# Decoder with routed experts: single scatters, deeper tile rings, head copies on ScalarE, input norms in three goes

**Trace summary.** The page is one execution under the profiler, slowest core; times in us unless marked ns, Lnnn a source line. Parts: engine busy times, 40 slices in busy tenths (PEclk is TensorE's granted clock), DMA queues, the critical chain, the costliest instruction groups (busy, mean ns, idle before and its releaser), DMA issues.

```text
span 509.4 us, 11540 instructions
## 1 busy us (share of the span) xinstructions
PE 421.4 (83%) x3061; PEld 357.4 (70%) x3061; DVE 316.7 (62%) x1042; ACT 294.6 (58%) x1026; POOL 292.3 (57%) x373
## 2 busy tenths in 40 slices
PE   3999999999999999998996969576887688676800
PEld 1788888888888888887885857465676577565600
DVE  6667778988898898889775873123224111068634
ACT  4486677777677777766664453457455455355500
POOL 3977675757766675675798764323324744145421
PEclk9999999999999999999997895799999999899965
DMA  8898000000000000000000000333344445643520
GB/s 253 311 399 268 1 7 6 1 7 6 2 7 7 7 1 6 6 2 7 16 24 29 23 27 25 108 83 107 97 126 138 153 138 132 208 126 97 142 83 26
DMA packets 31619, 40.94 MB, mean 80 GB/s; under 512 B 4035, under 2 KB 20453, under 8 KB 31557
## 3 DMA queue, kind: packets, MB, share of 16 engines
q1 hardware_dynamic: 28864, 34.87, 22.7%
q0 software_dynamic: 2496, 5.25, 2.8%
q10 hardware_dynamic: 196, 0.08, 0.1%
HBM read 24.84 MB, written 15.34 MB: 79 GB/s over the span
## 4 chain that ended last, share of the span: by engine, by line
PE 64%; DVE 10%; DMA 8%; issue 5%; POOL 4%; ACT 3%; DVEq 2%; SPq 1%; ACTq 1%; POOLq 0%
PE ps L1178 12%; PE ps L1186 7%; DMA x_in<-x_slots 6%; PE ps L1342 6%; PE ps L1254 6%; PE ps L1198 6%; PE ps L1242 5%; PE ps L1152 5%; PE ps L1129 4%; PE ps L1131 4%; PE ps L1130 4%; PE ps L1232 1%; ACT probs L526 1%; DVEq L912 1%; PE ps L1302 1%
## 5 line engine op out<-in xcount | busy, mean ns | idle before, releaser
L658 POOL DMA_INDIRECT y_tokens<-y_out,y_to x46 | 45.3, 985 | 88.2 <-DVE y_out L913 87.0
L526 ACT ACTIVATE probs<-ps,negmax 128x128 f32<-128x128 f32 x256 | 90.6, 380 | 6.9 <-DVE negmax L775 6.9
L492 ACT ACTIVATE g_sb<-ps,vec_cols 128x128 f32<-128x128 f32 x184 | 65.6, 367 | 42.2 <-PE ps L1242 38.7
L533 ACT ACTIVATE probsT<-ps 128x512 f32<-128x512 f32 x64 | 38.3, 598 | 79.1 <-PE ps L1186 79.1
L1178 PE MATMUL ps<-rotT 64*128 64x128 f32 x512 | 75.8, 290 | 0.6 <-ACT rotT L538 0.5
L1178 PEld LDWEIGHTS ps<-rotT 64*128 64x128 f32 x512 | 63.4, 192 | 14.2 <-issue 7.8
L1254 PE MATMUL ps<-w_sb,g_sb 128*128 x368 | 70.3, 301 | 0.6 <-issue 0.4
L643 POOL TENSOR_TENSOR probs<-probs,rden 128x512 f32<-128x512 f32 x64 | 66.5, 1040 | 3.0 <-DVE rden L780 3.0
L638 POOL TENSOR_TENSOR rot<-rope_cos,rope_sin 128x256 f32<-128x256 f32 x64 | 46.6, 728 | 29.8 <-DVE rope_sin L770 29.5
L912 DVE TENSOR_TENSOR y_to<-x_in,routes 128x1 uint32<-128x1 f32 x46 | 8.1, 175 | 88.0 <-PE ps L1254 84.2
L1242 PE MATMUL ps<-xT,w_in 128*128 128x128 f32 x368 | 59.0, 285 | 1.0 <-ACT g_sb L492 1.0
(11 more groups left out here) (142 smaller groups left out, 838.9 us busy)
## 6 DMA issues: line engine op xcount, KB each, us to landing
w_in<-in_L_ffn_w_dram SPq DMA_DIRECT2D x46, 256.0 KB, 2.8
x_slots<-zeros SPq DMA_DIRECT2D x8, 748.0 KB, 10.2
x_in<-x_slots SPq DMA_DIRECT2D x46, 68.0 KB, 1.9
x_slots<-zeros SPq DMA_DIRECT2D x8, 340.0 KB, 12.1
w_sb<-in_L_attn_w_qkv_dram SPq DMA_DIRECT2D x6, 256.0 KB, 4.5
ctx_in<-in_ctx_dram SPq DMA_DIRECT2D x16, 64.0 KB, 1.9
y_pair<-y_tokens SPq DMA_DIRECT2D x2, 512.0 KB, 5.8
x_all<-in_x_dram SPq DMA_DIRECT2D x1, 896.0 KB, 8.0
```

Source lines behind the costliest of these rows:

```text
L492: ins = act.activation(g_sb[:, u % 2, f, :], h_ps[which][:, j * SLOTS:(j + 1) * SLOTS], ACT.Gelu, bias=vec_cols[:, bass.ds(e * FT + (2 + f ...
L526: e = act.activation(probs[:, t, h, :], score_ps[t % 2][:, h * N:(h + 1) * N], ACT.Exp, bias=negmax[:, t, h:h + 1], accum_out=den[:, t, h: ...
L658: pool.indirect_dma_start(out=y_tokens, out_offset=bass.IndirectOffsetOnAxis(ap=y_to[:, n, :], axis=0), in_=y_out[:, n, :], in_offset=None ...
```

**Old kernel.**

- time, median of 3 runs: 514.94 us (513.12 to 515.8)
- time of the profiled execution: 511.23 us
- its span: 509.4 us
- PE busy: 421.4 us (83%)
- DVE / ACT / POOL busy: 316.7 / 294.6 / 292.3 us
- chain that ended last: PE 64%, DVE 10%, DMA 8%, issue 5%, POOL 4%, ACT 3%
- of that, DMA x_in<-x_slots: 6%

**Reference program.**

```python
def attn(x):                                   # 16 heads, HD = 64
    xn = (x - mu) / jnp.sqrt(var + 1e-05) * ln_gamma + ln_beta
    q, k, v = jnp.split(xn @ w_qkv, 3, axis=-1)
    qr, kr = rotate(q), rotate(k)
    probs = softmax(einsum('bhid,bhjd->bhij', qr, kr) * HD ** -0.5)
    return merge(einsum('bhij,bhjd->bhid', probs, v)) @ w_out + b_out
def moe(x):
    logits = (x @ gate_w + gate_b) / 0.9
    gate_probs = softmax(where(in_top_2(logits), logits, -inf))
    h = gelu(einsum('bsd,edf->bsef', x, w1) + b1)
    out = einsum('bse,bsed->bsd', gate_probs, einsum('bsef,efd->bsed', h, w2) + b2)
    return layernorm(out) * ln_g + ln_b
x = layernorm(x + attn(x))
x = layernorm(x + cross_attn(x, ctx, ctx))     # causal, scale 1/sqrt(128)
x = layernorm(x + moe(x))
```

**Modification.** Five things are changed. Batches 0 to 7 are routed as two sets (0 to 4, ranked in turn 9, and 5 to 7, ranked in turn 12), and the two scatters of a batch are dealt out one by one over the slots of turns 10 to 14; in turn 15 they stay in pairs. In the tile stage the scatters of the last set go one behind each of tiles 16 to 25; before, two behind each of tiles 16 to 20. The ring of x_in has 8 buffers for 4, that of w1_in 6 for 4. Values loaded from memory as indices are given with their known ranges. The copies of the heads' output go from VectorE to ScalarE. The norm statistics of the input, made one batch in each turn before, are made for batches 0 and 1, 2 and 3, and 4 to 15, in turns -3, -1 and 1.

```diff
-ROUTED = [(0, 8), (8, 11), (11, B)]
-GROUP_OF = [0, 0, 1]
+ROUTED = [(0, 5), (5, 8), (8, 11), (11, B)]
+GROUP_OF = [0, 0, 0, 1]
...
-RING, LEAD = 4, 3
+RING, LEAD = 8, 4
+W_RING = 6
...
-        w1_in = sb("w1_in", [128, RING, F])
+        w1_in = sb("w1_in", [128, W_RING, F])
...
             def load(u):
                 g, t = group_of(u)
                 n = u % RING
-                row = sp.value_load(row_of[g][0:1, t:t + 1])
-                e = sp.value_load(expert_of[g][0:1, t:t + 1])
+                row = sp.value_load(row_of[g][0:1, t:t + 1]).with_bounds(min_val=0, max_val=ROWS[g] - SLOTS)
+                e = sp.value_load(expert_of[g][0:1, t:t + 1]).with_bounds(min_val=0, max_val=E - 1)
                 after(sp, s_xt, u - RING + 1)
                 after(sp, s_y, u - RING + 1)
                 sp.dma_start(x_in[:, n, :], x_slots[g][bass.ds(row, SLOTS), :]).then_inc(s_x_in[n], 16)
-                after(sp, s_h, 2 * (u - RING) + 2)
-                sp.dma_start(w1_in[:, n, :], w1.rearrange("e d f -> (e d) f")[bass.ds(e * D, D), :]).then_inc(s_w1_in[n], 16)
+                after(sp, s_h, 2 * (u - W_RING) + 2)
+                sp.dma_start(w1_in[:, u % W_RING, :], w1.rearrange("e d f -> (e d) f")[bass.ds(e * D, D), :]
+                             ).then_inc(s_w1_in[u % W_RING], 16)
...
+            def heads_copy(b, r, o):
+                act.wait_ge(s_pv, 2 * b + o + 1)
+                act.activation(headsT[:, r, 4 * o:4 * o + 4, :].rearrange("p a b -> p (a b)"), pv_ps,
+                               ACT.Copy).then_inc(s_heads, 1)
...
                     rotT_copy(b, t.ring(0), 2)
+                if t.has(-1):
+                    heads_copy(b - 1, t.ring(-1), 0)
+                if t.has(0):
                     exps(b, 0)
...
-            def scatter(c, n):
+            def scatter(c, n, j):
...
-                for j in range(2):
-                    pool.indirect_dma_start(out=x_slots[g], out_offset=bass.IndirectOffsetOnAxis(ap=rows[:, j, n:n + 1], axis=0),
-                                            in_=x_all[:, n, :], in_offset=None).then_inc(s_scattered[c], 16)
+                pool.indirect_dma_start(out=x_slots[g], out_offset=bass.IndirectOffsetOnAxis(ap=rows[:, j, n:n + 1], axis=0),
+                                        in_=x_all[:, n, :], in_offset=None).then_inc(s_scattered[c], 16)
...
-                if LATE + 4 <= u < LATE + 4 + ROUTED[2][1] - ROUTED[2][0]:
-                    scatter(2, ROUTED[2][0] + u - LATE - 4)
+                if LATE + 4 <= u < LATE + 4 + 2 * (B - ROUTED[3][0]):
+                    i = u - LATE - 4
+                    scatter(3, ROUTED[3][0] + i // 2, i % 2)
...
-                if t.has(3):
-                    dve.wait_ge(s_x[0 if b + 3 < 2 else 1], 16)
-                    norm_x.moments(dve, [x_all[:, b + 3, 0:D]])
+                if b in X_NORMS:
+                    n0, n1 = X_NORMS[b]
+                    dve.wait_ge(s_x[0 if n0 < 2 else 1], 16)
+                    norm_x.moments(dve, [x_all[:, n, 0:D] for n in range(n0, n1)], n0)
...
+X_NORMS = {-3: (0, 2), -1: (2, 4), 1: (4, B)}
...
+SCATTER_AT = {(10, 0): [(0, 0, 0)], (10, 1): [(0, 0, 1)], (10, 2): [(0, 1, 0)], (10, 3): [(0, 1, 1)],
+              (11, 0): [(0, 2, 0)], (11, 1): [(0, 2, 1)], (11, 2): [(0, 3, 0)], (11, 3): [(0, 3, 1)],
+              (12, 1): [(0, 4, 0)], (12, 2): [(0, 4, 1)],
+              (13, 0): [(1, 5, 0)], (13, 1): [(1, 5, 1)], (13, 2): [(1, 6, 0)], (13, 3): [(1, 6, 1)],
+              (14, 1): [(1, 7, 0)], (14, 2): [(1, 7, 1)],
+              (15, 0): [(2, 8, 0), (2, 8, 1)], (15, 1): [(2, 9, 0), (2, 9, 1)], (15, 2): [(2, 10, 0), (2, 10, 1)]}
+RANKED = [9, 12, 14]
```

More of the change, by code:

```diff
@@ L235, in __init__, with moments @@
                 self.tiles_done = 0
-            def moments(self, dve, tiles):
+            def moments(self, dve, tiles, at=0):
                 k = len(tiles)
@@ L241, in moments @@
                 for t, tile in enumerate(tiles):
-                    dve.bn_stats(self.stats[:, t, :], tile).then_inc(self.s_stats, 1)
+                    dve.bn_stats(self.stats[:, at + t, :], tile).then_inc(self.s_stats, 1)
                 dve.wait_ge(self.s_stats, self.tiles_done)
@@ L245, in moments, with root @@
                 for t in range(k):
-                    dve.bn_aggr(self.mv[:, t, :], self.stats[:, t, :]).then_inc(self.s_mv, 1)
+                    dve.bn_aggr(self.mv[:, at + t, :], self.stats[:, at + t, :]).then_inc(self.s_mv, 1)
                 dve.wait_ge(self.s_mv, self.tiles_done)
-                dve.tensor_scalar(self.veps[:, 0:k], self.mv[:, 0:k, 1], EPS, None,
+                dve.tensor_scalar(self.veps[:, at:at + k], self.mv[:, at:at + k, 1], EPS, None,
                                   ALU.add).then_inc(self.s_veps, 1)
-            def root(self, pool, n, k=1):
+            def root(self, pool, n, k=1, at=0):
                 pool.wait_ge(self.s_veps, n)
-                pool.tensor_tensor(self.rstd[:, 0:k], self.veps[:, 0:k], half[:, :].to_broadcast([128, k]),
+                pool.tensor_tensor(self.rstd[:, at:at + k], self.veps[:, at:at + k], half[:, :].to_broadcast([128, k]),
                                    ALU.pow).then_inc(self.s_rstd, 1)
-        norm_x, norm_1, norm_2 = Norm("norm_x"), Norm("norm_1"), Norm("norm_2")
+        norm_x, norm_1, norm_2 = Norm("norm_x", B), Norm("norm_1"), Norm("norm_2")
         norm_f, norm_3 = Norm("norm_f", WIDE), Norm("norm_3", WIDE)
@@ L325, in decoder_kernel @@
         s_gexp = sem("gate_exp_made")
-        s_gsteps = [sem(f"gating_{c}_steps_done") for c in range(3)]
-        s_choice = [sem(f"choice_{c}_steps_done") for c in range(3)]
+        s_gsteps = [sem(f"gating_{c}_steps_done") for c in range(len(ROUTED))]
+        s_choice = [sem(f"choice_{c}_steps_done") for c in range(len(ROUTED))]
         s_summed = sem("earlier_batches_summed")
         s_rank = sem("ranks_made")
-        s_rsteps = [sem(f"row_{c}_steps_done") for c in range(3)]
+        s_rsteps = [sem(f"row_{c}_steps_done") for c in range(len(ROUTED))]
         s_rows = sem("rows_made")
@@ L333, in decoder_kernel @@
         s_tiles = sem("tile_list_made")
-        s_scattered = [sem(f"x2_scattered_{c}") for c in range(3)]
+        s_scattered = [sem(f"x2_scattered_{c}") for c in range(len(ROUTED))]
         s_x_in = [sem(f"tile_x_loaded_{n}") for n in range(RING)]
-        s_w1_in = [sem(f"tile_w1_loaded_{n}") for n in range(RING)]
+        s_w1_in = [sem(f"tile_w1_loaded_{n}") for n in range(W_RING)]
         s_xt = sem("tile_x_transposed")
@@ L443, in _ @@
             sp.wait_ge(s_tiles, 1)
-            sp.wait_ge(s_scattered[0], SCATTERED[0])
-            sp.wait_ge(s_scattered[1], SCATTERED[1])
+            for c in range(3):
+                sp.wait_ge(s_scattered[c], SCATTERED[c])
             for u in range(LEAD):
@@ L450, in _ @@
                     sp.wait_ge(s_tiles, 2)
-                    sp.wait_ge(s_scattered[2], SCATTERED[2])
+                    sp.wait_ge(s_scattered[3], SCATTERED[3])
                 load(u)
@@ L499, in begin @@
                 act.wait_ge(s_tiles, 1)
-                e = act.value_load(expert_of[0][0:1, 0:1])
+                e = act.value_load(expert_of[0][0:1, 0:1]).with_bounds(min_val=0, max_val=E - 1)
                 gelu(0, 0, e)
@@ L508, in tile @@
                         act.wait_ge(s_tiles, 2)
-                    e = act.value_load(expert_of[g][0:1, t:t + 1])
+                    e = act.value_load(expert_of[g][0:1, t:t + 1]).with_bounds(min_val=0, max_val=E - 1)
                 if u + 2 < ALL_TILES:
@@ L572, in iteration @@
                     rotT_copy(b + 1, t.ring(1), 0)
+                if t.has(-1):
+                    heads_copy(b - 1, t.ring(-1), 1)
                 if t.has(0):
@@ L661, in drain @@
             def drain(b, slot):
+                for c, n, j in SCATTER_AT.get((b, slot), []):
+                    scatter(c, n, j)
+                if (b, slot) in ((9, 3), (12, 3)):
+                    gate_exp(RANKED.index(b))
                 if (b, slot) == (B, 0):
-                    gate_exp(1)
-                    shift(0)
-                    shift(1)
+                    gate_exp(2)
+                    for c in range(3):
+                        shift(c)
                 for u in EARLY.get((b, slot), []):
@@ L678, in iteration @@
                     normalise(b, 0)
[L679 to L685, removed]
                 drain(b, 0)
@@ L697, in iteration @@
                     normalise(b, 1)
[L698 to L703, removed]
                 drain(b, 1)
-                if t.has(3):
-                    norm_x.root(pool, b + 4)
+                if b in X_NORMS:
+                    n0, n1 = X_NORMS[b]
+                    norm_x.root(pool, list(X_NORMS).index(b) + 1, n1 - n0, n0)
                 if b == -2:
@@ L714, in iteration @@
                     normalise(b, 2)
[L715 to L720, removed]
                 drain(b, 2)
@@ L729, in iteration @@
```

(68 more changed lines are left out.)

**Forecast.** TensorE was taken to set the pace over most of the span, with gains where it idles, in turns 12 to 15 and the expert tiles. 515 - 4 - 20 - 3 + 3.5 + 2 = 493.5; predicted 494 us, range 485 to 504.

**Outcome.** The kernel now needs 5.2% less time.

| | before | after |
|---|---|---|
| time, median | 515.37 us (4 runs, 513.12 to 516.48) | 488.06 us (4 runs, 487.39 to 490.19) |
| ratio, 95% interval | | 0.948 (0.944 to 0.953) |
| profiled execution, its span | 511.23, 509.4 us | 487.48, 485.7 us |
| PE / DVE / ACT / POOL busy, us | 421.4 / 316.7 / 294.6 / 292.3 | 399.1 / 298.3 / 300.3 / 288.6 |

The changed kernel takes 27.3 us less by the medians. The spans of the two profiled executions differ by 23.7 us, and it is this difference that the traces divide up.

The account below looks back on a forecast made before the run.

Parts of the forecast that it names:

- 4 us saved in turns 12 to 15: Turns 12 to 15, GpSimd crowded with scatters: earlier, single scatters, at most four a turn before turn 15, save 4 us.
- 3 us in the first twelve tiles: Expert tiles, first twelve: eight x_in buffers for four were to save 3 us.
- 20 us in the tiles behind them: Expert tiles after the twelfth: 34 tiles at 2.6 us instead of 3.2 us, 34 x 0.6 = 20 us saved.
- 3.5 us lost in a stall: Tile 29: the second group's last scatter comes behind tile 25 instead of 20, a stall of some 3.5 us.
- 2 us lost to a burst of norms: Turn 1: twelve norms in one go take 5 us of VectorE and may hold TensorE 2 us.
- A tile costs 2.43 us of TensorE work and will take 2.6 us: Expert tiles, 17 matmuls each: 3.2 us a tile, 2.43 us of it TensorE work; expected 2.6 us with eight buffers.
- TensorE's wait for the rows of a tile (x_in, 30.6 us before) goes with eight buffers: Expert tiles: 30.6 us in 26 waits for x_in; with eight buffers the load has four tiles more.
- The rival, that deeper loads collide with the writes of tile rows: Tiles keep 3.2 us as DMA engines collide; later scatters and norms cost 5 us: 519 us; chance of slower 0.04.
- 34 tiles save 20 us and the stall takes back 3.5, so 16.5 us: Tiles after the twelfth: 34 x 0.6 = 20 us saved, less some 3.5 us of stall at tile 29.
- The head copies on ScalarE are free, since it has room: Every turn: two 687 ns head copies land on ScalarE, 35.88 of 50 us busy; no cost in the sum.

**Why the kernel became faster, and where the prediction went wrong.**

The main cause is the tile stage, and two parts of the change make it: deeper rings, with which the rows of a tile are there in time, and known ranges of the indices, with which TensorE's sequencer no longer holds up the w2 matmuls. With the deeper rings alone put into the kernel before it took 495.93 us, with the known ranges alone 492.6 us (the kernel before beside them: 510.78 us), and with both 478.27 us (beside it: 515.12 us), a ratio of 0.930 (0.922 to 0.937). The whole change reaches only 0.948 (0.944 to 0.953). The rest of it costs some 10 us: by the traces 7.7 of them in one stall ahead of tile 29, 3.2 among the first twelve tiles, and about nothing, on balance, ahead of the tiles (tile 0 begins at 318.3 us, and at 318.1 us with rings and ranges alone).

The prediction was 494 us, with a range of 485 to 504 us, and 488.06 us were measured. That the time came so near is in part luck, for its steps fared worse. It had five terms: 4 us saved in turns 12 to 15, 3 us in the first twelve tiles, 20 us in the tiles behind them, 3.5 us lost in a stall, 2 us lost to a burst of norms. In the traces the first three are 14.7, 2.5 and 29.7 us, the stall is 11.2 us, the burst 0.5 us at most, and the plain turns lose 10.3 us that the prediction had at nothing. The large misses cancel.

- **A tile costs 2.43 us of TensorE work and will take 2.6 us: wrong, and the main step that failed.** It took TensorE's busy time for work. The 17 records of a tile follow each other every 0.11 us when nothing holds them, which is 1.9 us. The rest was TensorE's sequencer: for each w2 matmul it worked through two groups of register operations (173 and 37 ns) and an assertion (18 ns) on the unbounded index, 0.42 us from one matmul to the next. The prediction did not have the known ranges in its sum at all. With rings and ranges, tiles 12 to 28 took 2.11 us each where they had taken 3.24; with the rings alone it was 2.69 us, near the 2.6 predicted, for the ring was all that the prediction had reckoned with.
- **TensorE's wait for the rows of a tile (x_in, 30.6 us before) goes with eight buffers: right in mechanism.** With the rings alone it fell to 8.8 us; with the ranges alone it stayed at 30.6 us.
- **The rival, that deeper loads collide with the writes of tile rows: it did not come.** The loads of x_in did land later, 2.7 us after their issue in the median for 1.9 us, and the DMA engines were busy 0.73 from 410 to 440 us for 0.58, but with eight buffers that stays hidden: most tiles follow each other after 1.90 us.
- **The later last scatter stalls tile 29 by 3.5 us: the term was far too small.** The step to tile 29 grew from 2.6 to 13.8 us. The prediction gives no working for the 3.5 us and had tiles of 2.6 us. At 1.9 us a tile TensorE runs ahead of GpSimd, whose indirect DMAs follow each other every 1.26 us and come two to a tile, the result's and the single scatter's: 2.5 us for each tile. With the same ten scatters in pairs behind tiles 16 to 20, the last scatter is the 15th indirect DMA from tile 16 on and not the 20th, the step is 6.2 us, and the kernel takes 478.83 us, a ratio of 0.939 (0.931 to 0.947).
- **34 tiles save 20 us and the stall takes back 3.5, so 16.5 us: near, by two errors that cancel.** From tile 12 to tile 45 it took 110.4 us before and 91.9 us after, 18.5 us less; 29.7 us were won by the pace and 11.2 lost in the stall.
- **The head copies on ScalarE are free, since it has room: wrong.** In the full change the plain turns lost 10.3 us, which the prediction had at nothing. Alone in the kernel before, the copies made a plain turn 18.6 us instead of 17.7, and the kernel 522.28 us, a ratio of 1.016 (1.006 to 1.025); with them put back on VectorE in the changed kernel a plain turn was 17.7 us again. ScalarE was busy 73% of the time, but the copy stands at a place in its order where the output projection waits for it.
- **Earlier, single scatters save 4 us in turns 12 to 15: more there, and paid for before.** These turns took 87.2 us before (85.3 us with only the rings or only the ranges changed), 72.5 us in the full change, 78.3 us in it with the copies back on VectorE, and 83.2 us with only the head copies moved. So the scatters and the extra set win 7 to 9 us there without the copies. But the extra set costs VectorE a ranking and gate work in turns 9 and 10: 20.2 and 21.8 us for 17.7 with the copies on VectorE, 19.5 and 18.6 us, against a plain turn of 18.6, with the copies on ScalarE. Turn 16 then began at 315.9 us with the copies on VectorE, where kernels without these parts had 314.7 to 317.2 us, and at 313.3 us in the full change. In time it comes to nothing: the full change and the full change with the copies put back on VectorE took 488.06 and 488.4 us; and rings and ranges alone, 478.27 us, are near the full change with its last scatters in pairs, 478.83 us. These two were timed beside different runs of the kernel before (ratios 0.930 and 0.939, with intervals that overlap), so a few us between them aren't excluded.
- **The burst of twelve norms holds TensorE for 2 us: it did not show.** Its three kinds of instruction took 3.5 us of VectorE instead of 5 (the prediction's own two terms, 12 x 283 ns and as much again, add up to 6.8), and turn 2 began 0.5 us later; kernels without the burst began it between 52.2 and 53.6 us, so that is within their spread. No kernel was run with the norms alone.

What stays open: the sum by parts is known from single kernels, not for every pair of parts; the scatters and the extra set were never run alone; where the 3.2 us among the first twelve tiles go, and why the gate work on five numbers a partition takes 2.27 us on VectorE, was not tried.

**What to carry to other kernels.**

Give every register that indexes an on-chip operand its known range, and look at the sequencer's rows of a hot line: an engine can look busy while its sequencer computes addresses; compare operations run in the stretch, not busy time. A deeper ring pays only until the next queue becomes the slowest, so recount what feeds it at the new pace; here two indirect DMAs to a tile, 2.5 us of GpSimd, were too slow once a tile took 1.9 us. An engine that is idle a quarter of the time need not have a free place for a copy on which the pacing engine waits.

**What the runs showed of the hardware.**

- An indirect DMA of 128 rows occupies GpSimd for 0.96 us, and the next starts 0.30 us after its end, without another wait: 19 in a row, one every 1.26 us. The rows of the last scatter landed 2.29 us after the instruction's start, 1.34 us after its end. The Trainium skill, "Perfetto Trace Analysis", section "DMA Instruction — SWDGE (GPSIMD)", says that the profiler ends such an instruction when the last descriptors have been generated, not when the data have been moved, and the 1.34 us agree.
- For a matmul operand indexed by a register, an index without a known range cost an assertion (18 ns) and two groups of register operations (173 and 37 ns in one tile); with the range, one of 46 ns. ScalarE's and VectorE's operands lost their assertions too. The addresses of SyncE's DMA loads had none, and their 43 and 46 ns stayed.
- TensorE's busy time didn't show this work: in the same 30 us it was busy 28.3 us with 196 records and 28.4 us with 251.
- After the wait of 11.8 us TensorE was granted a clock of 0.50 (1.2 GHz) from its restart at 410.4 to 415.3 us: the step from tile 29 to 30 took 3.7 us instead of 1.9. After the wait of 4.1 us, with the scatters in pairs, that step took 3.7 us too.
- ScalarE copied a 128x512 PSUM block in 607 ns, VectorE in 687 ns. With only this copy moved to the quicker engine, the kernel took 522.28 us, a ratio of 1.016 (1.006 to 1.025).
